# Two of four channel tiles of a causal convolution move from TensorE to ScalarE and GpSimd; a second set of attention buffers behind the last scan

## The chip, the core and the metric

One NeuronCore of a Trainium2 chip runs the whole program. The metric is the device time of one launch in microseconds (us). Three runs of the kernel before gave 4850.55, 4856.55 and 4857.78 us; their median is 4856.55 us.

## What is computed

For 8 sequences of 1024 tokens and 256 channels: a layer norm with a modulation, then a Mamba layer run forwards and backwards over the sequence with a gated residual, then a second norm with modulation and an attention layer whose q, k and v are mixtures of 16 experts. The part that the change touches is the convolution inside the Mamba layer: a depthwise causal convolution with 4 taps over 512 inner channels, followed by a SiLU, and after it the selective scan.

```python
xz = jnp.einsum('bld,ed->ble', x, Win);  u, z = jnp.split(xz, 2, axis=-1)
uc = jnp.pad(transpose(u), ((0, 0), (0, 0), (D_CONV - 1, 0)))
uc = conv_general_dilated(uc, convw, (1,), 'VALID', feature_group_count=D_INNER) + convb
u = silu(transpose(uc));  dt = softplus(dtr @ Wdt.T + bdt)
h = exp(dt * A) * h + dt * u * B          # for each of 16 states, token by token
y = sum_n h * C + u * D;   out = (y * silu(z)) @ Wout.T
...
probs = softmax(causal(q @ k.T / 8));  attn = probs @ v
out = sum_e (attn * rw[e]) @ o_proj[e]
```

## The kernel before

All arithmetic is float32. The 512 inner channels are 4 tiles of 128 partitions (j = 0 to 3). A sequence is worked through in 4 units s: forward first half, forward second half, backward first half, backward second half, each of 512 tokens. A unit has 16 states, so a sequence has 64 steps, and a step has 4 slots, one for each channel tile: 256 slots to a sequence. A loop turn is one sequence; the loop runs over the 8 sequences (a first turn, six steady turns, a last turn), with a prologue ahead of it and an epilogue behind it.

In each slot every engine has a fixed core of work (`core`, five functions of that name): GpSimd multiplies `dub` with a broadcast row of B into `binp` (L1448, ring of 4, two slots ahead), ScalarE forms the decay exp(A dt) into a PSUM bank `dec` (L1297, one slot ahead), VectorE runs the scan over 512 tokens into `hst` (L1673), TensorE transposes a finished state into `hT` (`turn`, L1073), and then VectorE adds it, times C, into `acc` (L1653) for three of four token tiles, while for the fourth ScalarE scales it (`weigh`, L1277) and TensorE sums it (L1081).

All other work is cut into pieces with a name, a unit and a tile, such as `V:1.2` (unit 1, tile 2), and a table written out by hand, `TABLE`, gives for each engine the pieces that it issues behind the core of each slot: 64 rows (one to a step) of 4 slots. A `+` is work for the next sequence, a `-` work for the one before (the attention layer runs one sequence behind the scans). Each engine works strictly in that order, and semaphores make it wait where another engine is late. The prologue issues the `+` pieces at once, the epilogue the `-` pieces, those of attention in the order that `alone` gives.

The pieces that the change touches:

- `U` projects one channel tile (TensorE, L894), and ScalarE evicts it with three tokens of history into one of two `upad` buffers (L1153 to L1156).
- `Va` and `V` are the convolution: four matmuls of a diagonal matrix `cdiag[:, j, k, :]` with `upad` shifted by k, summed in PSUM (L900; a float32 matmul shows as two records). ScalarE evicts the sum with the bias into `us` (`V`, L1161). `dg` makes the diagonals on GpSimd (L1385), once for each direction and tile, and `ddiag` with `dg:s.4` (L1390).
- `sl` is the SiLU on all of `us` (L1166), between two table loads. Then come `X`, `D`, `sp` (softplus, ScalarE), `ad` and `dm` (GpSimd, L1395 and L1400), which give `dtb` and `dub` for the unit's first scan.
- `p_pw`, `p_h`, `p_st2`, `p_pw2`, `p_base` are the first norm and modulation of the next sequence; `l_pw`, `l_h`, `l_T`, `l_sq`, `l_rn`, `l_lg`, `l_gt` those of the second, with the gating. `modulate` (L1358, L1360) is GpSimd's.
- `q` (64 pieces) are the expert projections, `S`, `E`, `PT`, `PV`, `M`, `OT`, `FOa`, `FO` the eight query tiles of attention: scores, exp, transpose, product with v, the spread over 16 experts on GpSimd (`M`, L1428), its transpose and the output projection. `prob`, `probT`, `mixed`, `attn`, `mxs` and `rsum` exist once; `probT` is taken twice in a tile, for the transposed probabilities and for the transposed `mixed`.

Of the kernel before, what the change touches and what calls it, by code (L numbers as in the profile page):

```python
# [14 lines left out]
ALU = mybir.AluOpType  # L15
# [39 lines left out]
BLAG = 2  # L55
BLEAD = 1
# [5 lines left out]
    "p_T": 4, "U": 16, "V": 16, "W": 16, "X": 4, "C": 4, "D": 16, "Z": 16, "yT": 16, "yo": 16,  # L62
# [8 lines left out]
def banks_of(stage, k):  # L71
# [29 lines left out]
 0| C:0 /  / W:0.3 / yT:3.0- yT:3.1-  # L101
 1|  / yo:3.0- / yT:3.2- / yo:3.1- yo:3.2-
 2| yo:3.3- / Y0:0 Z:0.0 / Va:1.0 /
 3|  / Z:0.1 V:1.0 /  / U:1.2
 4| Z:0.2 l_T.0- /  / l_T.1- / Va:1.1
 5|  / V:1.1 /  / l_T.2-
 6|  / l_T.3- Va:1.2 /  / l_lg-
 7|  / U:1.3 V:1.2 / Va:1.3 V:1.3 q.0- / q.1- q.2-
 8| Xa:1 X:1 / q.3- / q.4- / D:1.0
 9| W:1.0 / U:2.0 /  / D:1.1  # L110
10| U:2.1 / D:1.2 /  / q.5-
11| W:1.1 q.6- / q.7- D:1.3 /  / q.8-
# [48 lines left out]
60| V:0.3+ /  / U:1.0+ /
61| Xa:0+ X:0+ W:0.0+ D:0.0+ /  /  / D:0.1+ W:0.1+ yo:2.3
62| D:0.2+ W:0.2+ /  /  /
63| D:0.3+ / U:1.1+ /  /
ACT
 0|  / C:0 U:1.1 /  / W:0.3
 1|  /  /  / YE:3-
 2|  /  /  /
 3| l_n.0- / Z:0.0 /  /
 4| l_n.1- V:1.0 Z:0.1 /  / Z:0.2 / U:1.2  # L170
 5|  /  /  / l_T.0-
 6| l_T.1- V:1.1 / l_T.2- / l_T.3- l_sq- /
 7| U:1.3 / V:1.2 V:1.3 / l_ge- / sl:1
 8|  / X:1 /  /
 9| D:1.0 /  / U:2.0 W:1.0 / sp:1.0
10|  /  / D:1.1 U:2.1 / D:1.2
11| W:1.1 /  / sp:1.1 D:1.3 /
12| sp:1.2 /  /  /
13|  / W:1.2 /  /
14|  / C:1 /  /  # L180
15| sp:1.3 /  /  /
16| W:1.3 / Z:0.3 /  /
17|  / zs:0 / YE:0 /
18|  /  /  / V:2.0
# [32 lines left out]
51|  /  /  / OT.7- zs:2
52|  /  /  /
53|  /  / p_n.0+ /
54|  / Z:3.0 p_n.1+ / Z:3.1 / Z:3.2  # L220
55| p_xn.0+ Z:3.3 p_T.0+ / p_T.1+ /  / p_xn.1+
56| p_T.2+ /  / p_T.3+ /
57|  / U:0.0+ U:0.1+ /  / V:0.0+
58|  / U:0.2+ / zs:3 / V:0.1+
59|  /  / U:0.3+ V:0.2+ /
60|  / V:0.3+ / sl:0+ U:1.0+ /
61|  / X:0+ W:0.0+ / D:0.0+ sp:0.0+ / D:0.1+
62| W:0.1+ /  / sp:0.1+ / D:0.2+
63| sp:0.2+ /  / D:0.3+ / W:0.2+ sp:0.3+
POOL  # L230
 0| dm:0.3 /  /  / yo:2.3-
 1|  /  /  / yo:3.0-
 2|  / yo:3.1- / yo:3.2- / yo:3.3-
 3| l_pw- /  / l_h.0- /
 4| l_h.1- /  /  /
 5| l_h.2- /  /  / l_h.3-
# [48 lines left out]
54|  / p_h.0+ p_h.1+ p_h.2+ /  / p_pw2.0+ p_h.3+
55|  / p_pw2.1+ yo:2.1 /  /
56|  /  /  / p_base.0+
57| p_base.1+ /  /  /
58|  /  /  /
59| p_base.2+ /  /  /  # L290
60|  /  /  /
# [1432 lines left out]
```

## Time and profile before

| | us |
|---|---|
| median of three runs | 4856.55 |
| profiled execution | 4866.79 |
| its span, first to last instruction | 4864.0 |
| up to the first scan | 102.06 |
| from the last scan's start (4609.55) to the end | 254.4 |

| engine | busy us | share of the span |
|---|---|---|
| TensorE (PE) | 4260.7 | 88% |
| VectorE (DVE) | 4196.1 | 86% |
| GpSimd (POOL) | 3536.7 | 73% |
| ScalarE (ACT) | 2956.2 | 61% |

A turn of the steady loop takes about 571 us. Row boundaries in the turn of the fifth sequence, by the starts of its scans: row 0 at 2338.0 us, row 8 at 2416.3, row 32 at 2619.7, row 52 at 2801.0, row 60 at 2875.6, and the next turn at 2907.9. Busy times of one engine are unions, so two overlapping instructions count once; a "mean ns of one" is longer than the share of one in such a union.

### The profile page before, as it was taken

Reading aid. Unit: us, or ns where it says so; the run is one execution under the profiler, and the core shown is the slowest. Engines: PE = TensorE matmul, PEld = TensorE weight load, DVE = VectorE, ACT = ScalarE, POOL = GpSimd, SP = SyncE. Lnnn points to the kernel's source line nnn. Section 1 sums busy time; section 2 is a strip of 40 time slices with the busy share of each in tenths; the row PEclk is TensorE's granted clock in tenths of the full one; section 3 lists DMA queues with packets and bytes.
Section 4 is the critical chain, followed back from the end, with each engine's and each line's share of the span. In section 5 each row is a group of like instructions: output and inputs, shape, how many; then the busy total and the mean of one; then the engine's idle time right before and its main releaser. Section 6 shows DMA issues by size and latency. Waiting matters only on the chain. (4 is left out here: it accounts for less than half of the span.)

```text
span 4864.0 us, 72555 instructions
## 1 busy us (share of the span) xinstructions
PE 4260.7 (88%) x22704; PEld 3139.7 (65%) x22704; DVE 4196.1 (86%) x5936; ACT 2956.2 (61%) x5136; POOL 3536.7 (73%) x2993
## 2 busy tenths in 40 slices
PE   5777789998899888998899988998889988899786
PEld 2554457775677656775577756776567765677585
DVE  2888889988999989998899888998899988998841
ACT  4666665577655676666665676556765667556501
POOL 5777876789767896678776887668976688767611
PEclk7888899999999999999999999999999999999787
DMA  2111111211111111111111111111111111111110
GB/s 75 37 40 42 44 57 41 63 41 62 45 47 53 54 53 41 51 56 49 52 46 62 42 55 48 46 55 55 53 40 50 53 52 48 53 50 47 41 30 17
DMA packets 149157, 236.35 MB, mean 49 GB/s; under 512 B 19592, under 2 KB 70792, under 8 KB 147376
## 3 DMA queue, kind: packets, MB, share of 16 engines
q1 hardware_dynamic: 148784, 231.72, 15.3%
q8 instruction: 192, 3.15, 0.3%
q14 instruction: 181, 1.48, 0.1%
HBM read 205.40 MB, written 26.26 MB: 48 GB/s over the span
## 5 line engine op out<-in xcount | busy, mean ns | idle before, releaser
L1448 POOL TENSOR_TENSOR binp<-dub,brow 128x512 f32<-128x512 f32 x2048 | 2574.7, 1274 | 849.0 <-DVE hst L1673 694.4
L1297 ACT ACTIVATE dec<-dtb,aneg 128x512 f32<-128x512 f32 x2048 | 1398.0, 689 | 982.1 <-DVE hst L1673 974.9
L1073 PE MATMUL hT<-ident,hst 128*128 128x128 f32 x8192 | 1281.8, 286 | 354.7 <-DVE acc L1653 312.5
L1073 PEld LDWEIGHTS hT<-ident,hst 128*128 128x128 f32 x8192 | 983.1, 146 | 833.4 <-DVE hst L1673 450.7
L1673 DVE TENSOR_TENSOR_SCAN hst<-dec,carry,binp 128x512 f32<-128x512 f32 x1024 | 1292.1, 1276 | 153.0 <-ACT dec L1297 90.4
L1673 DVE TENSOR_TENSOR_SCAN hst<-dec,binp 128x512 f32<-128x512 f32 x1024 | 1232.8, 1218 | 176.5 <-POOL binp L1448 70.3
L1653 DVE SCALAR_TENSOR_TENSOR acc<-hT,ct,acc 128x512 f32<-128x512 f32 x1536 | 1125.4, 733 | 64.2 <-PE hT L1073 59.8
L1011 PE MATMUL side<-wexp,h2T 128*128 128x192 f32 x3800 | 715.5, 335 | 16.2 <-DVE bufh L1604 12.7
L1011 PEld LDWEIGHTS side<-wexp,h2T 128*128 128x128 f32 x3800 | 629.3, 195 | 50.5 <-DVE bufh L1604 26.7
L900 PE MATMUL side<-upad,cdiag 128*128 128x512 f32 x1024 | 478.7, 598 | 4.1 <-issue 3.1
L1277 ACT ACTIVATE wgt<-hT,ct 128x512 f32<-128x512 f32 x512 | 344.8, 673 | 24.0 <-PE hT L1073 23.1
L1604 DVE SCALAR_TENSOR_TENSOR bufh<-side,rw,bufh 128x192 f32<-128x192 f32 x890 | 325.8, 417 | 25.9 <-PE side L1011 25.9
L1081 PE MATMUL ysum<-ident,wgt 128*128 128x128 f32 x2048 | 318.9, 280 | 0.1
L955 PE MATMUL side<-xnT,win 128*128 128x512 f32 x512 | 268.1, 649 | 28.9 <-DVE yg L1522 17.0
L900 PEld LDWEIGHTS side<-upad,cdiag 128*128 128x128 f32 x1024 | 182.8, 192 | 171.0 <-issue 164.8
L894 PE MATMUL side<-xnT,win 128*128 128x512 f32 x512 | 271.4, 658 | 1.9 <-ACT xnT L1146 1.3
L1428 POOL TENSOR_TENSOR bufh<-attn,rw 128x1024 f32<-128x1024 f32 x64 | 121.7, 1902 | 200.8 <-DVE attn L1633 200.8
L1081 PEld LDWEIGHTS ysum<-ident,wgt 128*128 128x128 f32 x2048 | 250.0, 145 | 0.4 <-ACT wgt L1277 0.4
L982 PE MATMUL side<-wout,yg 128*128 128x256 f32 x1000 | 244.9, 391 | 0.5 <-DVE yg L1522 0.4
L982 PEld LDWEIGHTS side<-wout,yg 128*128 128x128 f32 x1000 | 190.3, 200 | 27.3 <-issue 5.0
L1395 POOL TENSOR_TENSOR dtb<-dtb,dub 128x512 f32<-128x512 f32 x128 | 163.1, 1274 | 58.4 <-ACT dtb L1201 58.3
L1161 ACT ACTIVATE us<-side,vecs 128x512 f32<-128x512 f32 x128 | 87.5, 683 | 143.1 <-PE side L900 142.7
(219 smaller groups left out, 4808.1 us busy)
## 6 DMA issues: line engine op xcount, KB each, us to landing
brow<-b_scratch SPq DMA_DIRECT2D x512, 256.0 KB, 3.2
wexp<-in_wqkv SPq DMA_DIRECT2D x64, 384.0 KB, 4.1
hyt<-partial_scratch SPq DMA_DIRECT2D x128, 128.0 KB, 2.9
bufx<-in_x SPq DMA_DIRECT2D x8, 1024.0 KB, 5.7
partial_scratch<-bufx SPq DMA_DIRECT2D x8, 1024.0 KB, 5.8
partial_scratch<-hyt SPq DMA_DIRECT2D x64, 128.0 KB, 1.8
wexp<-in_wo SPq DMA_DIRECT2D x8, 1024.0 KB, 5.2
out<-ft SPq DMA_DIRECT2D x64, 128.0 KB, 1.8
```

The costliest lines, as they stand in the source:

```text
L894: mm = pe.matmul(bk[0][:], win[back][:, k, j * P:(j + 1) * P], x[:, ::-1] if back else x, start=(k == 0), stop=(k == KD - 1))
L900: mm = pe.matmul(bk[0][:], cdiag[:, j, k, :], upad[:, j % 2, k:k + UL], start=(k == 0), stop=(k == NTAP - 1))
L982: mm = pe.matmul(bk[0][:, 0:D], yg[:, k % 2, j, :], wout[s // 2][:, j, :], start=(j == 0), stop=(j == J - 1))
L1011: mm = pe.matmul(bk[0][:, h * QW:(h + 1) * QW], h2T[:, k, t * P:(t + 1) * P], wq[:, g % 2, k, e * QW:(e + 1) * QW], start=(k == 0), stop=( ...
L1073: mm = pe.transpose(hT[hbank(q)][:, j * P:(j + 1) * P], hst[:, i % 2, j, t * P:(t + 1) * P], ident[:])
L1081: mm = pe.matmul(ysum[n][:, j * P:(j + 1) * P], wgt[:, (len(BACK) * i + n) % GRING, j * P:(j + 1) * P], ident[:], is_transpose=True, start ...
L1277: act.activation(wgt[:, g % GRING, :], hT[hbank(q)][:], ACT.Copy, scale=ct[:, s % 2, q % J, i % NS:i % NS + 1]).then_inc(s_wgt, 1)
L1297: act.activation(dec[r % DRING][:], dtb[:, s % 2, j, :], ACT.Exp, scale=aneg[s // 2][:, j, n:n + 1]).then_inc(s_dec, 1)
L1448: pool.tensor_tensor(binp[:, r % RING, :], dub[:, s % 2, j, :], brow[:, i % BROWS, :], ALU.mult)\
L1604: ins = dve.scalar_tensor_tensor(v, src, w, v, ALU.mult, ALU.add)
L1653: dve.scalar_tensor_tensor(v, hT[hbank(q)][:], ct[:, s % 2, t, n:n + 1], v, ALU.mult, ALU.add)\
L1673: dve.tensor_tensor_scan(hst[:, i % 2, j, :], dec[r % DRING][:], binp[:, r % RING, :], first, ALU.mult, ALU.add).then_inc(s_scan, 1)
```

## The change

Channel tiles 1 and 3 (`LOCAL`) are no longer convolved by TensorE; tiles 0 and 2 (`ONPE`) are as before. For a local tile ScalarE writes `us = w0*upad + bias` and three scaled copies `tap = wk*upad[k:]` into a ring of two buffers (`cA`, `cB`: four activations), and GpSimd adds the three to `us` (`cv`, six pieces to a unit). `sl` then waits for both. `U` waits, before it overwrites `upad`, for the taps of the local tile that lay there. `cdiag` is made for two tiles only.

Behind the last scan (the epilogue) the scan's buffers `hst`, `dtb`, `dub` serve as two sets of attention buffers (`room`), with `probT` and the transposed `mixed` apart, and `alone` gives an order in which tile i+1 starts before tile i ends. In the prologue and the epilogue alone, VectorE does the modulation in place of GpSimd. `TABLE` is new throughout, for all five engines; parts of it stand in the diff.

```diff
@@ TABLE @@
 PE
- 3|  / Z:0.1 V:1.0 /  / U:1.2
- 7|  / U:1.3 V:1.2 / Va:1.3 V:1.3 q.0- / q.1- q.2-
+ 3| l_T.0- Z:0.2 /  / l_T.1- / U:1.2
+ 4| l_T.2- / l_T.3- / l_lg- U:1.3 / q.0- q.1-
...
 ACT
- 6| l_T.1- V:1.1 / l_T.2- / l_T.3- l_sq- /
+ 3| Z:0.1 / l_n.1- / Z:0.2 l_T.0- / cA:1.1
+ 4|  / U:1.2 l_T.1- / l_T.2- l_T.3- l_sq- /
+ 5| cB:1.1 l_ge- U:1.3 /  /  /
...
-60|  / V:0.3+ / sl:0+ U:1.0+ /
-61|  / X:0+ W:0.0+ / D:0.0+ sp:0.0+ / D:0.1+
-62| W:0.1+ /  / sp:0.1+ / D:0.2+
-63| sp:0.2+ /  / D:0.3+ / W:0.2+ sp:0.3+
+60| U:0.3+ / cA:0.3+ /  / cB:0.3+
+61| V:0.2+ / sl:0+ /  / X:0+
+62| D:0.0+ W:0.0+ / sp:0.0+ D:0.1+ / sp:0.1+ /
+63| D:0.2+ W:0.1+ / U:1.0+ sp:0.2+ C:0+ / D:0.3+ / sp:0.3+
 POOL
- 3| l_pw- /  / l_h.0- /
- 4| l_h.1- /  /  /
- 5| l_h.2- /  /  / l_h.3-
+ 3| l_pw- / l_h.0- l_h.1- /  / l_h.2- l_h.3-
+ 4| cv:1.0 / l_rn- cv:1.1 /  /
...
-59| p_base.2+ /  /  /
-61| p_base.3+ / dg:0.4+ /  / yo:2.2
-62| ad:0.0+ / dm:0.0+ /  / ad:0.1+
-63|  / dm:0.1+ ad:0.2+ / dm:0.2+ / ad:0.3+
+58|  / p_base.0+ /  / cv:0.0+
+59|  /  / cv:0.1+ /
+60| cv:0.2+ / p_base.1+ / cv:0.3+ / cv:0.4+ cv:0.5+
+61|  /  /  / yo:2.2
+62| p_base.2+ /  /  /
+63| ad:0.0+ p_base.3+ / dm:0.0+ ad:0.1+ / dm:0.1+ ad:0.2+ / ad:0.3+ dm:0.2+
@@ alone @@
-    order = {"S": -4, "E": -3, "PT": 0, "PV": 3, "M": 4, "OT": 5, "FOa": 6, "FO": 6}
+    order = {"S": 0, "E": 4, "PT": 5.5, "PV": 8, "M": 8.4, "OT": 12, "FOa": 15.2, "FO": 16.5}
     ...sorted by 7 * tile + order
@@ program @@
+        def room(seg, i):
+            return (1, *heads) if seg != "epilogue" else (2, *tails[i % 2])
@@ scalar @@
+                held = 4 * s + j - 2
+                if held % J in LOCAL:
+                    need(act, s_tap, done(b, 12 * len(LOCAL), 3 * (len(LOCAL) * (held // J) + LOCAL.index(held % J)) + 2))
...
+            def weigh_tap(b, s, j, k):
+                g = 3 * (len(LOCAL) * s + LOCAL.index(j)) + k - 1
+                need(act, s_cv, done(b, 12 * len(LOCAL), g - CRING))
+                act.activation(tap[:, g % CRING, :], upad[:, j % 2, k:k + UL], ACT.Copy,
+                               scale=convw[s // 2][:, j, k:k + 1]).then_inc(s_tap, 1)
...
@@ gpsimd @@
+            def cv(b, s, k, *_):
+                g, j = 3 * len(LOCAL) * s + k, LOCAL[k // 3]
+                pool.wait_ge(s_tap, done(b, 12 * len(LOCAL), g))
+                if k % 3:
+                    pool.wait_ge(s_cv, done(b, 12 * len(LOCAL), g - 1))
+                pool.tensor_tensor(us[:, j, :], us[:, j, :], tap[:, g % CRING, :], ALU.add).then_inc(s_cv, 1)
@@ vector @@
+            def l_h(b, s, i, bk, tn, seg):
+                if seg == "epilogue":
+                    dve.wait_ge(s_ln, done(b, 2, i // 2))
+                    dve.wait_ge(s_modl, 16 * (b + 1))
+                    modulate(dve, b, i, modl, s_lh1, s_lh)
```

## Rows read from the trace of the kernel before

**Rows 1.** The page: busy time of each engine, share of the span, instructions.
```profile
PE 4260.7 (88%) x22704; PEld 3139.7 (65%) x22704; DVE 4196.1 (86%) x5936; ACT 2956.2 (61%) x5136; POOL 3536.7 (73%) x2993
```

**Rows 2.** Windows of one steady turn: rows 0-7, 8-31, 32-51, 52-59, 60-63.
```profile
core 0: us, PE busy (x) PEld busy (x) DVE busy (x) ACT busy (x) POOL busy (x), PEclk, DMA share, GB/s
2338.00:2416.00 78.00, 65.33 (x348) 47.68 (x348) 70.59 (x108) 46.36 (x94) 63.72 (x57) 0.96 0.15 43
2416.00:2620.00 204.00, 188.89 (x1072) 145.39 (x1071) 195.62 (x275) 123.53 (x207) 145.64 (x120) 0.98 0.16 51
2620.00:2801.00 181.00, 173.36 (x1010) 133.05 (x1011) 164.24 (x236) 117.62 (x208) 136.96 (x112) 1.00 0.16 50
2801.00:2876.00 75.00, 58.73 (x275) 38.28 (x275) 65.60 (x97) 51.25 (x90) 66.02 (x62) 0.95 0.17 53
2876.00:2908.00 32.00, 29.45 (x137) 17.43 (x136) 27.48 (x30) 29.68 (x47) 29.12 (x25) 0.95 0.21 71
```

**Rows 3.** Waits in that turn: total us, times, longest.
```profile
ACT us L1161 <- PE side L900: 16.9, 9, 3.8
...
DVE hst L1673 <- ACT dec L1297: 18.4, 14, 3.3
DVE hst L1673 <- POOL binp L1448: 6.0, 6, 2.2
DVE acc L1653 <- PE hT L1073: 5.2, 11, 1.1
```

**Rows 4.** The same windows for the convolution's matmuls (L900) alone, their sum.
```profile
sum 570.00, PE 59.53 PEld 22.61; mean PE 11.91 PEld 4.52
```

**Rows 5.** Groups by line, whole run: the operations nearest to those added and removed.
```profile
L1448 POOL TENSOR_TENSOR binp<-dub,brow 128x512 f32<-128x512 f32 x2048 | 2574.7, 1274 | 849.0 <-DVE hst L1673 694.4 <-DMA brow<-b_scratch 149.4
...
L1161 ACT ACTIVATE us<-side,vecs 128x512 f32<-128x512 f32 x128 | 87.5, 683 | 143.1 <-PE side L900 142.7
...
L1199 ACT ACTIVATE dtb<-dtb 128x512 f32<-128x512 f32 x128 | 79.9, 624 | 0.3
...
L1385 POOL TENSOR_TENSOR cdiag<-ident,convw 128x512 f32<-128x512 f32 x64 | 66.6, 1042 | 1.1 <-DVEq L1506 1.1
```

**Rows 6.** Single lines of VectorE: durations min/median/max in ns.
```profile
L1522 DVE TENSOR_TENSOR yg<-ybuf,sz x32: 681/1269/1631, 287.8 to 4622.8; 128x512 f32<-128x512 f32 x32
...
L1673 DVE TENSOR_TENSOR_SCAN hst<-dec,binp x1024: 1189/1218/1251, 102.1 to 4477.6; 128x512 f32<-128x512 f32 x171
```

**Rows 7.** Timeline of GpSimd where one turn passes into the next.
```profile
2322.34 1.27 POOL L1395 TENSOR_TENSOR dtb<-dtb,dub 128x512 f32<-128x512 f32 x1 [0.71 <-ACT dtb L1201]
...
2340.78 1.28 POOL L1400 TENSOR_TENSOR dub<-dtb,us 128x512 f32<-128x512 f32 x1
```

**Rows 8.** Timeline of the prologue: start us, us, engine and line.
```profile
26.08 4.03 POOL L1385 TENSOR_TENSOR cdiag<-ident,convw 128x512 f32<-128x512 f32 x4 [1.08 <-DVEq L1506]
30.07 1.26 POOL L1358 TENSOR_TENSOR bufh<-bufh,modp 128x512 f32<-128x512 f32 x1
...
46.29 2.07 ACT L1125 ACTIVATE h2T<-bufh,nmx,rsx 128x256 f32<-128x256 f32 x4 [1.30 <-POOL nmx L1329]
...
76.39 1.28 ACT L1166 ACT_TABLE_LOAD   x1
```

**Rows 9.** Timeline behind the last scan: GpSimd's modulation, its first and last of eight.
```profile
4635.59 1.26 POOL L1358 TENSOR_TENSOR bufh<-bufh,modl 128x512 f32<-128x512 f32 x1 [2.19 <-ACT bufh L1125]
...
4644.63 1.26 POOL L1360 TENSOR_TENSOR bufh<-bufh,modl 128x512 f32<-128x512 f32 x1
```

**Rows 10.** Windows of the attention tiles behind the last scan (columns as in rows 2).
```profile
4745.00:4853.00 108.00, 75.25 (x303) 57.46 (x303) 19.86 (x57) 19.52 (x42) 20.26 (x15) 0.77 0.03 9
```

**Rows 11.** The chain that ended last: first and last of eight spreads (L1428), one projection.
```profile
4748.24 1.91 POOL bufh L1428
...
4839.18 3.75 PE hT L1060 x8
...
4850.10 1.90 POOL bufh L1428
```

More of the change, by code:

```diff
@@ L217 @@
[L217 to L225, printed above, removed]
[L226 to L236 removed]
+ 2|  / Z:0.0 / l_n.0- V:1.0 /
@@ new lines @@
+ 3| Z:0.1 / l_n.1- / Z:0.2 l_T.0- / cA:1.1
+ 4|  / U:1.2 l_T.1- / l_T.2- l_T.3- l_sq- /
+ 5| cB:1.1 l_ge- U:1.3 /  /  /
+ 6|  / cA:1.3 /  /
+ 7| V:1.2 / cB:1.3 /  / U:2.0
+ 8|  /  / sl:1 /
+ 9|  / X:1 /  / D:1.0
+10| D:1.1 /  / sp:1.0 / D:1.2
+11|  / sp:1.1 /  /
+12|  / Z:0.3 / sp:1.2 / U:2.1
+13|  / zs:0 /  /
+14| C:1 / D:1.3 / W:1.0 W:1.1 /
+15| sp:1.3 / W:1.2 /  /
+16|  / W:1.3 /  /
+17|  /  /  / YE:0
+18|  / cA:2.1 /  /
+19| V:2.0 /  /  / cB:2.1
+20|  /  /  /
+21|  /  / U:2.2 /
+22| U:2.3 /  /  /
@@ new lines @@
+23| cA:2.3 /  / cB:2.3 /
+24|  /  / V:2.2 U:3.0 / Z:1.0
+25| U:3.1 / sl:2 /  /
+26| X:2 /  / D:2.0 / D:2.1
+27| sp:2.0 /  /  / W:2.0
+28| W:2.1 sp:2.1 /  /  / C:2
+29|  / D:2.2 / sp:2.2 /
+30| Z:1.1 /  / D:2.3 /
+31| W:2.2 / sp:2.3 / Z:1.2 /
+32|  / W:2.3 / Z:1.3 / zs:1
+33|  /  / YE:1 /
+34| cA:3.1 /  /  /
+35|  / V:3.0 / cB:3.1 /
+36| U:3.2 /  /  /
+37|  / a_T.0- a_T.1- a_T.2- a_T.3- / E.0- PT.0- /
+38| OT.0- /  / E.1- / PT.1-
+39| OT.1- / U:3.3 / E.2- /
+40|  / cA:3.3 / PT.2- /
+41| cB:3.3 V:3.2 /  / Z:2.0 /
@@ new lines @@
+16|  /  /  /
+17| q.21- yT:0.0 /  /  / q.22-
+18| yT:0.1 yo:0.0 /  /  /
+19|  /  / q.23- q.24- / q.25-
+20| yT:0.2 / q.26- yo:0.1 /  / q.27-
+21|  /  / q.28- /
+22| q.29- / q.30- / q.31- /
+23|  /  / yT:0.3 yo:0.2 q.32- /
+24|  /  /  /
+25|  / q.33- / q.34- /
+26|  /  /  /
+27| q.35- q.36- / q.37- / q.38- / q.39-
+28| q.40- / q.41- / q.42- /
+29|  /  / q.43- / q.44- yo:0.3
+30|  /  / q.45- /
+31| q.46- /  / q.47- /
+32| q.48- q.49- /  / q.50- / q.51-
+33| yT:1.0 q.52- / q.53- / yo:1.0 /
+34|  / q.54- /  / yT:1.1
@@ new lines @@
+35|  / q.55- /  / q.56-
+36| q.57- q.58- / yT:1.2 / yo:1.1 / q.59- q.60-
+37| q.61- / q.62- q.63- / S.0- PV.0- / yo:1.2
+38|  / S.1- /  / PV.1- FO.0-
+39| S.2- /  /  /
+40|  / FO.1- /  /
+41| PV.2- S.3- yT:1.3 /  /  /
+42|  /  /  / FO.2- PV.3-
+43| S.4- /  /  /
+44|  /  / FO.3- /
+45|  / PV.4- /  /
+46|  / S.5- / yo:1.3 /
+47|  /  /  / FO.4-
+48|  /  / PV.5- /
+49|  /  /  / S.6-
+50| FO.5- / PV.6- / S.7- /
+51|  / yT:2.0 / FO.6- / PV.7- yo:2.0
+52|  /  / FO.7- / yT:2.1
+53|  /  / p_st+ / yo:2.1
@@ L369 @@
  8|  /  /  /
  9|  /  /  /
-10|  /  /  /
-11|  / bl:0.1 /  / w_ld.2-
-12|  /  /  /
+10| bs:1 /  /  /
+11|  /  /  /
+12| bl:0.1 w_ld.2- /  /  /
 13|  /  /  /
@@ L468, in plan @@
         }
+    made = rows["DVE"]["prologue"][0]
+    for k in range(2):
+        at = next(i for i, p in enumerate(made) if p[0] == "p_st2" and p[3] == k)
+        made[at:at] = [p for p in rows["POOL"]["prologue"][0] if p[0] == "p_h" and p[3] // 2 == k]
+    at = next(i for i, p in enumerate(rows["DVE"]["epilogue"][0]) if p[0] == "l_lg")
+    rows["DVE"]["epilogue"][0][at:at] = [p for p in rows["POOL"]["epilogue"][0] if p[0] == "l_h"]
     home, turn = {}, 0
```

590 lines of the change are left out of this document (286 added, 304 removed).

## The prediction

> **What bounds the kernel now.** I read the page first. TensorE and VectorE are both near 87% over the whole span [rows 1], so the page alone does not say which of them the end waits for. The windows of one steady turn do. Cut at the table's rows, the turn of 570 us has VectorE busy 523.5 us (the sum of its column) and TensorE 515.8 [rows 2]. In rows 8 to 31 VectorE is busy 195.6 of 204 us, which leaves 8.4. In rows 32 to 51 TensorE comes to 173.4 of 181 and VectorE to 164.2: here TensorE is the tight one and VectorE loses 16.8. In rows 52 to 63, the passage into the next turn, VectorE loses 13.9 of 107 us while GpSimd is busy 95.1 and ScalarE 80.9. So the scan engine idles 46.5 us a turn, and that is all that a lighter TensorE can ever give back in a turn; the scans, read-outs and expert additions are untouched.
>
> Who ends that idle time is in the waits of the turn: ScalarE's decays 18.4 us, GpSimd's inputs 6.0, TensorE's transposed states 5.2 in front of a read-out [rows 3]. The first of these is partly TensorE's doing, because ScalarE works in order, stands 16.9 us a turn in front of a convolution eviction until the matmuls are through [rows 3], and cannot form a decay meanwhile.
>
> Outside the loop stand 102 us before the first scan and 254 us behind the last one's start.
>
> **The convolution in the loop.** The taps cost TensorE 59.5 us a turn [rows 4]; half go, 29.8 us, and TensorE falls from 515.8 to 486 of 570, 85%. ScalarE loses 8 evictions a turn at 0.683 and gains 32 activations from SBUF to SBUF. No row has a scaled copy of that kind; the nearest is the exp from SBUF into SBUF, 0.624, and the upper bound the eviction's 0.683 [rows 5]. I take 0.624: +20.0 - 5.5 = +14.5 us a turn, to 383 of 570 (up to +16.4 by the bound). GpSimd gains 24 additions a turn of two 128x512 operands, at the 1.274 of its own product of the same form, and loses 4 diagonals at 1.042 [rows 5]: +30.6 - 4.2 = +26.4, from 441.5 to 468, 82%. No engine's total passes VectorE's 523.5, so the averages allow a gain; what decides is how the pieces fall.
>
> I go by the five stretches of rows 2, with the table's pieces counted into them.
> - Rows 8 to 31: two local tiles less, 7.5 us for TensorE, and expert pieces spread earlier (the new table begins q at row 4, not at 7). VectorE's 195.6 stays. Of the 8.4 idle I take 6 back: -6. Ends 0 and -8.4.
> - Rows 32 to 51: TensorE 173.4 - 7.4 = 166 and VectorE 164.2. Neither can pass the other by much and both still have gaps: 181 becomes 174, -7. Ends 0 and -15 (all but what TensorE itself needs).
> - Rows 52 to 59: two additions come in and two base pieces (four instructions) leave for later, so GpSimd stays at or under its 66 of 75 [rows 2]. 0, with ends -3 and +3.
> - Rows 60 to 63: against the gain. GpSimd's list here is 16 inputs, four additions, three base pieces (two instructions each), seven of ad and dm, one 128x256 addition: 33 instructions of 1.24 to 1.27 and a short one, 42 us, where the stretch takes 32 and GpSimd is busy 29.1 [rows 2]. Before, ad and dm start at 2322.3 and end at 2342.1, interleaved one to one with the inputs [rows 7]; now they stand in one row behind a base piece. The inputs may run up to four slots ahead, which buys some 4 us. I take +5; ends 0 (the delay is taken out of waits for ScalarE, which is as late there) and +10.
> - Rows 0 to 7: l_pw and all four l_h stand in row 3: the eight instructions of l_h alone are 10.2 us [rows 9] beside four inputs of 1.27, against some 7 us of scans and read-outs in that row, and l_rn in row 4 now waits for ScalarE's squares with two inputs queued behind it. VectorE loses 7.4 of 78 us in this stretch already [rows 2], and part of that is the same chain, met earlier. I take +4; ends -4 and +10.
>
> The sum is -4 us a turn, 570 to 566. The first and the last turn lack part of these pieces; I count seven turns: -28 us. The new wait of U for the taps, and of the taps for the additions, stand in ScalarE's order with decays behind them; they are hidden as long as GpSimd is less than a row late, and cost a VectorE stall of the same length when it isn't. That is in the +5 and in the upper ends.
>
> **The prologue.** GpSimd makes four diagonals, 4.03 us, before its first modulation at 30.07, and the second half's norm is applied at 46.29 [rows 8]. With VectorE modulating, the four diagonals are no longer ahead of it, and its eight products and sums cost about 0.68 each (its own product of two SBUF operands, at its shortest, 681 ns [rows 6]), not 1.27. Two groups of four instructions make 5 us less, and some 2 more for the start: 7 us, if the modulation rows have landed by 28 us; 5 if not. Then two tiles less on TensorE against ScalarE and GpSimd working beside it before the SiLU's table load at 76.39 [rows 8]: I take 5 for that. The chain behind the SiLU gets `U:1.0` and `C:0` into its middle, 2 us. Sum -10, ends -3 and -14.
>
> **Behind the last scan.** The modulation runs from 4635.59 to 4645.9, 10.3 us [rows 9]; ScalarE, which feeds it, is faster than that, and VectorE needs eight times 0.68, 5.5 us: -5. The eight attention tiles go in series today: from the first spread at 4748.24 to the last at 4850.10 are 101.9 us for seven tiles [rows 11], in a stretch where TensorE is busy only 75.25 of 108 at a granted clock of 0.77 [rows 10]. With two sets of buffers, the product with v, the spread (1.9) and its transpose of tile i+1 no longer wait for the projection of tile i, about 6 us [rows 11]; TensorE's own work becomes the bound: 75.25 x 101.9/108 = 71 us, and some 1 us a tile of handing over, 78. That is -24, less 2 for the start: -22. Ends -10 (half the tiles still in series) and -33 (no gaps, at a better clock).
>
> **Sum.** -28 - 10 - 5 - 22 = -65 us against the profiled execution's own 4866.8 us (span 4864.0 and 2.8 around it), 4801.8. That execution lies 10.2 above the median of the runs, so the median to expect is 4792.
>
> **A rule that speaks against it.** VectorE's product of two SBUF operands takes 1269 ns at the median in the loop and 681 at its shortest, behind the scans where GpSimd is nearly idle; the scans, with `dec` in PSUM, stay between 1189 and 1251 [rows 6]. So some operations of VectorE are held up by a busy GpSimd and the scans are not. The Trainium skill says so too (GPSIMD Engine Reference, Key points): the two engines share their SBUF interfaces, and contend when VectorE has two SBUF inputs or is in a two-port mode. By that rule alone, one could expect 192 new additions to hold up VectorE each time; by the rows the scans and read-outs, which read PSUM, are exempt.
>
> **Rivals.**
> 1. *The lighter TensorE frees more than the passage costs.* Most of the 18.4 us of waits for decays go with the 16.9 us that ScalarE waits for taps, and rows 60 to 63 cost nothing. For it: those two numbers. Against it: table loads and the SiLUs lie in the same waits. -15 a turn, -105 and -37: 4715. Chance 0.20.
> 2. *GpSimd's crowded rows become the bound.* Rows 60 to 63 and row 3 cost 10 each, and the middle gives back 6: +14 a turn, +98 - 37: 4918. It decides from about +5.5 a turn on, where the fixed 37 us are used up. For it: 42 us of work in a 32 us stretch. Against: a third of GpSimd's waits in the turn would have to vanish first. A milder form, +1 to +5, ends between 4827 and 4857. Chance 0.12 for the slow end, 0.11 for the mild one.
> 3. *Each new addition holds up VectorE*, from 681 to 1269 ns, 192 x 0.59 = +113: 4905. It needs an operation with two SBUF inputs beside every one; there are under 30 a turn. Chance 0.03.
> 4. *The buffers behind the last scan don't do what is said*: VectorE, which now also has the scores of tile i+2 in front of tile i+1's product, keeps the tiles in series. Then 4814 instead of 4792, and up to 4840 with a loop that stays even. Chance 0.07.
>
> **How the numbers follow.** My forecast, 4792 with the loop between -10 and +1 a turn (4750 to 4827), has a chance of 0.47. The range reaches down to the middle of rival 1 and up to where rival 2 begins to decide: 4725 to 4875. Leaving out the low half of rival 1 and most of rivals 2 and 3 leaves out 0.2. About 0.2% (9.7 us) is what a measurement of this kernel can tell from no change. Faster by more than that: 0.47 + 0.20 + half of the mild form of 2 + most of 4, 0.76 in all. Within it: 0.09. Slower: 0.15.
>
> **What would show it.** In the profile after: L900's successor with 512 records and 30 us a turn; 192 additions near 1.27 and 256 activations near 0.62; a steady turn of 566; VectorE's busy time unchanged, its waits for decays smaller in rows 8 to 51, and its waits for GpSimd's inputs larger in rows 60 to 3; the first scan near 92; from the last scan's start to the end some 227 us, with spreads about 11 us apart. Wrong would be: a turn over 571, an activation well over 0.68, additions that make the scans longer, or spreads still 14 us apart.

## The result, and the profile after

The changed kernel takes 4826.5 us (median of 4 runs, 4822.7 to 4829.0) where the kernel before takes 4857.2 beside it: ratio 0.9941, interval 0.9925 to 0.9957. That is 31 us faster; 65 were forecast. (The table below compares the two profiled executions, whose spans differ by 38.7, since that of before lies 10 us above its median.) The time lies in the range and the sign is right, but the loop went the other way: the gain comes from the two ends alone, and more of it than forecast.

| span, us | before | after | change | forecast |
|---|---|---|---|---|
| first scan starts | 102.1 | 94.5 | -7.6 | -10 |
| first turn | 523.9 | 515.0 | -8.9 | -4 |
| steady turn, mean of six | 571.4 | 576.3 | +4.9 (six: +29) | -4 (six: -24) |
| last turn | 554.8 | 555.3 | +0.5 | 0 |
| last scan's start to the end | 254.4 | 202.9 | -51.5 | -27 |

The page of the changed kernel, busy time of each engine: the loads are what was worked out.

```profile
PE 4068.5 (84%) x22192; PEld 3074.9 (64%) x22192; DVE 4213.2 (87%) x5952; ACT 3074.1 (64%) x5328; POOL 3714.5 (77%) x3137
```

Its groups by line over the whole run (inputs, additions, taps left on TensorE), and the scaled copies in two lists of single lines (min/median/max ns):

```profile
L1519 POOL TENSOR_TENSOR binp<-dub,brow 128x512 f32<-128x512 f32 x2048 | 2577.0, 1277 | 458.5 <-DVE hst L1762 386.7
...
L1459 POOL TENSOR_TENSOR us<-us,tap 128x512 f32<-128x512 f32 x192 | 245.1, 1276 | 109.3 <-ACT tap L1209 107.7
...
L934 PE MATMUL side<-upad,cdiag 128*128 128x512 f32 x512 | 244.1, 600 | 0.3 <-DVE ytmp L1600 0.3
```

```profile
L1217 ACT ACTIVATE us<-upad,vecs,convw x64: 797/801/821, 54.0 to 4431.4; 128x512 f32<-128x512 f32 x64
...
L1209 ACT ACTIVATE tap<-upad,convw x192: 701/708/729, 54.8 to 4437.5; 128x512 f32<-128x512 f32 x192
```

Windows of one steady turn, cut at the same rows and with the same columns as in [rows 2]:

```profile
2340.00:2431.00 91.00, 73.86 (x369) 56.10 (x368) 74.23 (x118) 48.79 (x104) 70.94 (x63) 0.85 0.15 44
2431.00:2623.00 192.00, 171.97 (x1007) 133.63 (x1006) 189.68 (x261) 128.27 (x210) 152.28 (x125) 0.99 0.16 50
2623.00:2806.00 183.00, 169.14 (x997) 131.44 (x995) 167.13 (x240) 124.21 (x216) 143.07 (x117) 0.99 0.15 48
2806.00:2881.00 75.00, 54.73 (x266) 38.76 (x266) 64.97 (x96) 50.59 (x88) 66.21 (x64) 0.86 0.18 56
2881.00:2915.00 34.00, 30.07 (x143) 18.50 (x142) 28.12 (x30) 30.92 (x51) 33.62 (x29) 0.95 0.22 68
sum 575.00, PE 499.77 PEld 378.42 DVE 524.12 ACT 382.78 POOL 466.12; mean PE 99.95 PEld 75.68 DVE 104.83 ACT 76.56 POOL 93.22
```

Read it against [rows 2] by VectorE's idle time (length less busy). Rows 8 to 31 give back the 6 us that were forecast (8.4 to 2.3). Rows 32 to 51 keep theirs (16.8 to 15.9), though TensorE now has 14 us to spare there. Rows 0 to 7 grow from 7.4 to 16.8. TensorE lost 32 matmuls a turn, taken as 29.8 us of work, but its busy time falls by only 16. Its granted clock is 0.85 in rows 0 to 7 and 0.86 in rows 52 to 59, where it was 0.96 and 0.95, so that its other work takes longer there. That comes mainly with the new order and not with the fewer matmuls, as two runs below show.

The waits of that turn, total us, times, longest:

```profile
DVE acc L1742 <- PE hT L1112: 10.8, 13, 2.6
...
DVE hst L1762 <- ACT dec L1362: 9.4, 8, 4.3
DVE hst L1762 <- POOL binp L1519: 9.1, 12, 1.9
...
ACT bufh L1164 <- POOL nmx L1394: 7.0, 2, 6.8
```

Against [rows 3], the scans' waits for decays halve, 18.4 to 9.4, and ScalarE's long waits for taps are gone, as forecast. In their place VectorE waits 9.1 for inputs (6.0 before) and 10.8 in front of read-outs (5.2 before).

Behind the last scan: the window of the eight attention tiles, and the first and last spread (L1499) in GpSimd's timeline, to be held against [rows 10, 11].

```profile
4752.00:4815.00 63.00, 56.23 (x295) 44.38 (x296) 19.34 (x56) 19.24 (x42) 19.56 (x14) 0.92 0.04 14
```

```profile
4756.05 1.90 POOL L1499 TENSOR_TENSOR dtb<-dub,rw 128x1024 f32<-128x1024 f32 x1 [95.36 <-DVE dub L1722]
...
4812.96 1.90 POOL L1499 TENSOR_TENSOR dtb<-dub,rw 128x1024 f32<-128x1024 f32 x1 [4.61 <-DVE dub L1722]
```

The spreads stand 8.1 us apart (56.9 us for seven) where they stood 14.6 apart, and the clock is 0.92 instead of 0.77.

### The profile page after: what moved, and what is told of

It reads as the page before. It is cut to its first block and busy times, and to the rows that moved or that the text cites. A ratio compares the mean times of both kernels' runs of the same rounds, so it can differ in the third digit from the quotient of the medians.

```text
span 4825.3 us, 72039 instructions
## 1 busy us (share of the span) xinstructions
PE 4068.5 (84%) x22192; PEld 3074.9 (64%) x22192; DVE 4213.2 (87%) x5952; ACT 3074.1 (64%) x5328; POOL 3714.5 (77%) x3137
## 5 line engine op out<-in xcount | busy, mean ns | idle before, releaser
L1112 PE MATMUL hT<-ident,hst 128*128 128x128 f32 x8192 | 1303.8, 289 | 416.3 <-DVE acc L1742 379.2
L1112 PEld LDWEIGHTS hT<-ident,hst 128*128 128x128 f32 x8192 | 994.7, 148 | 880.2 <-DVE hst L1762 494.4
L1762 DVE TENSOR_TENSOR_SCAN hst<-dec,binp 128x512 f32<-128x512 f32 x1024 | 1228.8, 1212 | 176.6 <-POOL binp L1519 106.4
L1762 DVE TENSOR_TENSOR_SCAN hst<-dec,carry,binp 128x512 f32<-128x512 f32 x1024 | 1287.8, 1271 | 74.3 <-ACT dec L1362 34.7
L1689 DVE SCALAR_TENSOR_TENSOR bufh<-side,rw,bufh 128x192 f32<-128x192 f32 x890 | 320.2, 406 | 14.6 <-PE side L1045 14.6
L1459 POOL TENSOR_TENSOR us<-us,tap 128x512 f32<-128x512 f32 x192 | 245.1, 1276 | 109.3 <-ACT tap L1209 107.7
L928 PE MATMUL side<-xnT,win 128*128 128x512 f32 x512 | 260.8, 637 | 10.8 <-DVE bufh L1689 6.1
L934 PE MATMUL side<-upad,cdiag 128*128 128x512 f32 x512 | 244.1, 600 | 0.3 <-DVE ytmp L1600 0.3
L1499 POOL TENSOR_TENSOR bufh<-attn,rw 128x1024 f32<-128x1024 f32 x56 | 106.4, 1900 | 120.9 <-DVE attn L1722 120.9
L1468 POOL TENSOR_TENSOR dub<-dtb,us 128x512 f32<-128x512 f32 x128 | 163.3, 1276 | 0.1
```

Of the source, the lines that this page charges most:

```text
L928: mm = pe.matmul(bk[0][:], win[back][:, k, j * P:(j + 1) * P], x[:, ::-1] if back else x, start=(k == 0), stop=(k == KD - 1))
L1112: mm = pe.transpose(hT[hbank(q)][:, j * P:(j + 1) * P], hst[:, i % 2, j, t * P:(t + 1) * P], ident[:])
L1689: ins = dve.scalar_tensor_tensor(v, src, w, v, ALU.mult, ALU.add)
L1762: dve.tensor_tensor_scan(hst[:, i % 2, j, :], dec[r % DRING][:], binp[:, r % RING, :], first, ALU.mult, ALU.add).then_inc(s_scan, 1)
```

## The experiments

All ratios are against the kernel before, in runs beside it. "Turn" is the mean of the six steady turns, from scan start to scan start.

**Loop and ends apart.** First the old loop with the new ends (the table of before besides):

```diff
-LOCAL = (1, 3); ONPE = (0, 2); PER["V"] = 8
+LOCAL = (); ONPE = (0, 1, 2, 3); PER["V"] = 16
```

> The table of before, all four tiles convolved on TensorE, and only the ends changed: VectorE modulates in prologue and epilogue, two sets of attention buffers behind the last scan. Theory 'ends' (the whole gain of the change lies outside the steady loop): turns as before, 571 us; the first scan 3 to 5 us earlier than 102; from the last scan's start to the end 203 us in place of 254, and the total 4857 - 55 = about 4802 us, below the changed kernel's 4826. Rival 'tail needs the new loop' (the shorter tail came from what the new order leaves behind it): the tail stays above 225 and the total above 4820.

4793.0 us, ratio 0.9875 (0.9855 to 0.9894), turn 569.8, first scan at 95.5, 201.3 us from the last scan's start. Then the new loop with the old ends (the modulation on GpSimd too):

```diff
-            return (1, *heads) if seg != "epilogue" else (2, *tails[i % 2])
+            return (1, *heads)
-    order = {"S": 0, "E": 4, "PT": 5.5, "PV": 8, "M": 8.4, "OT": 12, "FOa": 15.2, "FO": 16.5}
+    order = {"S": -4, "E": -3, "PT": 0, "PV": 3, "M": 4, "OT": 5, "FOa": 6, "FO": 6}
```

> The changed kernel with its ends put back: one set of attention buffers and the old order behind the last scan, GpSimd modulates everywhere. Theory 'ends': turns of 576 us, tail 254, first scan near 99, total 4826 + 51 + 5 = about 4880, which is slower than before. Rival 'loop gains in the timed runs': total under 4857.

4888.3 us, ratio 1.0067 (1.0049 to 1.0084), turn 577.5. The two parts add up: -63.5 and +31.8 make -31.7, and the whole change measures -30.7. So the ends are worth 64 us, the loop's change costs 32, and the old loop with the new ends beats both kernels.

**The modulation apart.** The changed kernel with the modulation on GpSimd again, buffers kept:

```diff
-                    modulate(dve, b, i, modp, s_ph1, s_ph)
+                    modulate(pool, b, i, modp, s_ph1, s_ph)
```

> The changed kernel, with the modulation ahead of the first scan and behind the last put back on GpSimd; buffers and order of the tail stay. It parts the ends' gain. The prediction gave VectorE's modulation 7 us in the prologue and 5 in the tail. Theory 'as predicted': first scan from 94.5 to 100 to 103, tail from 203 to 207 to 210, 4834 to 4843. Theory 'GpSimd's fewer free us in the prologue were the rest': first scan stays within 2 us of 94.5, 4826 to 4832.

4838.8 us, first scan at 97.4 (94.5 changed), tail 207.8 (202.9). Behind the last scan the modulation on VectorE is worth 4.9 us, as forecast; in the prologue 2.9, not 7. That holds beside the new convolution: with all taps on TensorE (the old loop with the new ends) the first scan comes 6.6 us earlier than before, 95.5 for 102.1. VectorE's timeline in the changed kernel:

```profile
29.26 0.69 DVE L759 TENSOR_TENSOR bufh<-bufh,modp 128x512 f32<-128x512 f32 x1 [5.78 <-DMA modp<-mod_scratch]
```

It is free at 23.5 and waits for the rows to land. An earlier start was not to be had: GpSimd, with two diagonals ahead of it instead of four, starts at 28.64 in the run above. The rows land between 28.2 and 29.8 us in these runs, so that the first scan can differ by 1 to 2 us without any cause in the kernel.

**The clock behind the last scan.** The kernel before, with throwaway matmuls where TensorE waits, three ahead of OT's wait and two ahead of FOa's, in the epilogue alone:

```diff
             def OT(b, s, i, bk, tn, seg):
+                    for _f in range(3):
+                        pe.matmul(bk[0][:], ident[:], wo[:, 0:2, :], start=True, stop=True)
                 need(pe, s_mix, done(b, 8, i))
```

> The kernel before, with matmuls that compute nothing put where TensorE waits behind the last scan: in each attention tile three (128x512) ahead of the wait for the mixed heads and two ahead of the wait for their transposed copy, thrown away. One buffer each, old order. Theory 'the clock': TensorE waits less, is granted more than 0.77 there, and the eight projection matmuls (3.75 us) fall towards 2 us, so that the tiles, 14.6 us apart, come 12 to 14 us apart in spite of the added work; end 0 to 20 us earlier, 4837 to 4857. Theory 'only the second buffers and the new order shorten the tail': added work stands in the chain or does nothing, tiles 14.6 to 18 us apart, 4857 to 4885, and the matmuls stay at 3.75 us whatever the granted clock.

4844.5 us, ratio 0.9977 (0.9967 to 0.9986); 241.7 us from the last scan's start instead of 254.4. Its window of the tiles; then the first half of the projection by line, first in the kernel before and then here; then one tile's two runs of filler in the timeline:

```profile
4740.00:4833.00 93.00, 86.56 (x369) 56.83 (x367) 18.39 (x51) 19.06 (x39) 19.70 (x15) 0.98 0.03 10
```

```profile
L1060 PE MATMUL side<-wexp,bufx 128*128 128x256 f32 x48 | 22.3, 647 | 9.6 <-issue 7.2 <-ACT bufx L1253 2.4
```

```profile
L1067 PE MATMUL side<-wexp,bufx 128*128 128x256 f32 x56 | 13.2, 379 | 0.0
```

```profile
4776.47 2.84 PE L1053 MATMUL dec<-wexp,ident 128*128 128x512 f32 x6
...
4780.02 1.88 PE L1063 MATMUL side<-wexp,ident 128*128 128x512 f32 x4
```

(L1053 is the filler ahead of the transposes, L1063 that ahead of the projection.) Each tile has 4.7 us of useless matmuls more (two runs of 2.84 and 1.88) and yet comes 13.1 us after the last one, not 14.6. The clock is 0.98, and a projection matmul takes 379 ns where the same group took 647 in the tail before. So theory "the clock" holds: in the old tail TensorE was slow because it kept pausing, about three times a tile for 0.5 to 3.5 us, and ran most of the projection at the lower of its two levels, 1.2 GHz instead of 2.4 (from 4779 to 4782 us the granted clock is 0.50); [rows 11] shows it as 3.75 us for eight. The Trainium skill says this as a rule (TensorE: Matmul & The Clock Gate, What's actually happening): the gate is set by how busy the engine has recently been. The trace agrees, 0.77 with the pauses and 0.98 with them filled.

**What relief of TensorE is worth.** In the old order, with 24 matmuls a turn fewer (tiles 1 and 3 get one matmul each):

```diff
+                if j % 2 == 0:
                     taps(s, j, bk, (0, 1))
```

> The kernel before, in its own order and with its own ends, but tiles 1 and 3 are convolved with their first tap alone (three of the four taps of these tiles are left out of the computation): TensorE loses 24 matmuls a turn, some 22 us, and nobody gets other work. It bounds what relief of TensorE can bring in the old order. The prediction's reading (rows 8 to 51 give back 13 us of 30 us of relief, some 9 of 22): turn 571 to about 562, 4794. Theory 'relief is worth little' (VectorE's 523 us and the chains set the turn): turn 568 to 571, 4835 to 4857. Rival of the prediction 'a lighter TensorE frees more': turn 556 or less, 4750.

4821.7 us, ratio 0.9928 (0.9908 to 0.9949), turn 566.2. Its window of rows 0 to 7:

```profile
2303.00:2381.00 78.00, 62.15 (x330) 45.49 (x331) 70.59 (x109) 46.87 (x96) 64.19 (x57) 0.94 0.14 45
```

Relief gives 5.2 us a turn in the old order, a little over half of what the prediction's reading gives. The figure is good to about 1.5 us: two other profiles of the old loop show turns of 570.3 (the filler run) and 569.8 (the new ends), not 571.4, and the one-tap profile is 12 us shorter than the median of its runs. In rows 32 to 63 the three profiles of the old loop agree to 0.4 us and the one-tap run is 4.9 shorter, so that is where the relief is. In the new order, with the 32 matmuls put back beside the real ones:

```diff
+                for k in range(NTAP):
+                    pe.matmul(bk[0][:], cdiag[:, ONPE.index(j), k, :], upad[:, j % 2, k:k + UL], start=True, stop=True)
                 taps(s, j, bk, (0, 1))
```

> The changed kernel, but TensorE runs the four tap matmuls of tiles 0 and 2 once more ahead of the real ones, into the same bank, and throws the first result away: TensorE gets back the 32 matmuls a turn (some 30 us) that the change took from it, all else stays (4826 us, steady turn 576). Theory 'relief is worth little here' (the loop goes by VectorE and by chains of waits; TensorE's spare time only lowered its granted clock, 0.85 in rows 0 to 7 and 0.86 in rows 52 to 59): the turn rises by 0 to 5 us, 4826 to 4861, and the granted clock of those rows rises again. Theory 'the relief is real and the new order eats more': the turn rises by 10 us or more, over 4896, since TensorE with 530 us of work in a turn of 576 is near the bound again.

4951.4 us, ratio 1.0198 (1.0182 to 1.0213), turn 591.6: 15.3 us a turn more. "Relief is worth little" falls. With these matmuls in the new order the turn is 20 us longer than before. They stand ahead of the real ones, so each of the evictions behind them also comes later; the run does not part that from the load.

The two runs also settle the clock. With 24 matmuls fewer in the old order it is 0.94 in rows 0 to 7 and 0.95 in rows 52 to 59, about as in two profiles of the old loop with all matmuls (0.96 and 0.93, 0.95 and 0.95); with the 32 put back in the new order it is 0.89 and 0.87. So the fall comes mainly with the new order and not with the fewer matmuls.

**Additions and copies.** The additions cut to 8 columns, then the scaled copies of taps 1 to 3 too:

```diff
-pool.tensor_tensor(us[:, j, :], us[:, j, :], tap[:, g % CRING, :], ALU.add)
+pool.tensor_tensor(us[:, j, 0:8], us[:, j, 0:8], tap[:, g % CRING, 0:8], ALU.add)
```

> The changed kernel, with the 192 additions of the convolution cut to 8 columns each (so in tiles 1 and 3 nearly all columns get the first tap alone, the rest of the addition is left out of the computation); count, place and waits of the additions stay. GpSimd loses some 1.2 us times 24, 28 us a turn. Theory 'chains and order, not GpSimd's load or its shared path to memory': turn within 2 us of 576, 4812 to 4840, and VectorE's busy sum of 524 a turn stays. Theory 'GpSimd's load': the additions of rows 3 to 7 and 40 to 42 stand in the way of the pieces behind them, turn 566 to 570, 4757 to 4785. Theory 'each addition holds up VectorE': VectorE's busy sum falls by over 5 us a turn and the turn with it.

4813.0 us, turn 575.9 (0.3 less, and at most 1 less, since this profile lies 5 us above the median of its runs), rows 0 to 7 at 87.8 instead of 91.9, what follows gives it back. The first scan starts at 90.4, not 94.5. GpSimd has 25 us a turn less to do and VectorE's busy time stays at 524.4 a turn. So neither GpSimd's load nor a hold-up of VectorE is the cost in the loop.

```diff
-act.activation(tap[:, g % CRING, :], upad[:, j % 2, k:k + UL], ACT.Copy, scale=...)
+act.activation(tap[:, g % CRING, 0:8], upad[:, j % 2, k:k + 8], ACT.Copy, scale=...)
```

> The changed kernel, with both the scaled copies of taps 1 to 3 and the additions cut to 8 columns each (in tiles 1 and 3 nearly all columns get the first tap alone, the rest is left out of the computation). Now ScalarE and GpSimd have about their old work, VectorE its 524 us, TensorE its relief of 30 us a turn, and only the new order of the rows is left of the loop's change. In the old order a relief of 22 us gave 571.4 to 566.2. Theory 'the new order costs the turn': in spite of the relief the turn stays at 572 to 576 and rows 0 to 7 at 86 to 90, 4790 to 4826. Theory 'ScalarE's and GpSimd's added work costs it': the turn falls to that of the old order with relief, 564 to 568, 4740 to 4770.

4801.7 us, ratio 0.9883 (0.9863 to 0.9903), turn 573.0. This run tells most, because its engines have nearly the loads of the one-tap run in the old order. The sums of the windows of one turn, one-tap run first:

```profile
sum 566.00, PE 499.41 PEld 373.20 DVE 523.63 ACT 368.40 POOL 441.31; mean PE 99.88 PEld 74.64 DVE 104.73 ACT 73.68 POOL 88.26
```

```profile
sum 574.00, PE 497.38 PEld 377.73 DVE 523.30 ACT 374.25 POOL 441.73; mean PE 99.48 PEld 75.55 DVE 104.66 ACT 74.85 POOL 88.35
```

TensorE, VectorE and GpSimd are alike to 2 us, ScalarE has 6 us more and the weight loads 4.5, and the turn is 6.8 us longer. What remains between them is the order of the pieces, and in it the shortened copies and additions, which keep their places and their waits. The waits of VectorE in rows 32 to 63, one-tap run first:

```profile
DVE hst L1677 <- ACT dec L1301: 9.9, 10, 2.3
DVE hst L1677 <- POOL binp L1452: 4.7, 4, 2.2
```

```profile
DVE acc L1742 <- PE hT L1112: 8.6, 9, 2.9
DVE hst L1762 <- ACT dec L1362: 3.8, 6, 1.5
```

In the new order VectorE waits 6.1 us less for decays and 2.2 less for inputs there, but 7.1 more for TensorE's transposed states (11.7 for 4.6) and some 5 more for pieces of the attention. The mean lengths over six turns, by stretch:

| rows | before | old order, one tap | new order, short | changed |
|---|---|---|---|---|
| 0-31 | 283.2 | 282.8 | 282.5 | 284.8 |
| 32-51 | 181.4 | 179.1 | 181.6 | 182.6 |
| 52-59 | 74.6 | 73.5 | 75.0 | 75.2 |
| 60-63 | 32.3 | 30.8 | 33.9 | 33.6 |
| turn | 571.4 | 566.2 | 573.0 | 576.3 |

From left to right: relief -5.2, new order +6.8, the added work +3.3 (copies 3.0, additions 0.3). By the medians of the runs, less what their two ends differ by, an estimate of the order's cost is 5 a turn rather than 7: 4801.7 less 4821.7, plus 59.6 for the ends (first scan and tail), over eight turns. It costs nothing up to row 31; its 7 us lie in rows 32 to 63, though the relief in that run is of 32 matmuls and not of 24.

**The norm and the gate, put back.** Rows 0 to 7 looked like the place, so the chain was first put back to its old rows 3 to 10:

```diff
 ACT
- 2|  / Z:0.0 / l_n.0- V:1.0 /
- 3| Z:0.1 / l_n.1- / Z:0.2 l_T.0- / cA:1.1
+ 2|  / Z:0.0 / V:1.0 /
+ 3| Z:0.1 l_n.0- /  / Z:0.2 / cA:1.1
...
```

> The changed kernel, with the chain of the second norm and the gate (its normalising copies, modulation, transposes, logits, gate, and the eleven first pieces of the read-out behind it) put back from rows 2 to 5 to the rows 3 to 10 that they had before; convolution and all else as changed. Theory 'the packed chain': rows 0 to 7 fall from 91.8 to some 80 us, and of the 12 the turn keeps 6 to 10: turn 566 to 570, 4757 to 4785. Theory 'the engines' loads': the chain only moves its wait to later rows, turn 574 to 578, 4812 to 4840. Theory 'the new convolution's own chain collides with the later gate' (copies and additions now lie in rows 3 to 7 as well): turn over 580, over 4850.

4919.6 us, ratio 1.0137 (1.0118 to 1.0156), turn 588.8. The window of rows 0 to 7 of one turn:

```profile
2377.00:2476.00 99.00, 73.00 (x324) 55.02 (x323) 68.36 (x108) 49.49 (x105) 73.08 (x64) 0.78 0.15 40
```

In the mean rows 0 to 7 take 96.6 and rows 8 to 31 take 200.0, with the clock down to 0.78 in the former. The turn is that of the third theory, a collision with the new convolution's own chain; the run itself shows only that VectorE waits 12.2 us in rows 0 to 7 for inputs (5.8 in the changed kernel) and 11.5 in front of read-outs (2.6). Then only its first step, the normalising copies, half a row later:

```diff
 ACT
- 2|  / Z:0.0 / l_n.0- V:1.0 /
- 3| Z:0.1 / l_n.1- / Z:0.2 l_T.0- / cA:1.1
+ 2|  / Z:0.0 / V:1.0 /
+ 3| Z:0.1 l_n.0- /  / Z:0.2 / l_n.1- cA:1.1 l_T.0-
```

> The changed kernel, with only the first step of the second norm moved: ScalarE's normalising copies l_n.0 and l_n.1 go from the third slot of row 2 and the second of row 3 to the first and the last of row 3, TensorE's first transposes l_T.0 and their copy follow by half a row. In the changed kernel ScalarE reaches l_n.0 in the very slot in which VectorE makes the statistics, stands there 6.75 us, and the decays queued behind it come late: VectorE waits 4.3 us a turn for them in row 3, 2.3 for TensorE. Theory 'the norm chain packed too tight': that wait goes and what is behind it is not late by as much, rows 0 to 7 from 91.9 to 88 to 90, turn 572 to 575, 4798 to 4818. Theory 'the chain is late anyway' (statistics, GpSimd's modulation and additions share the rows): row 4 takes what row 3 gives, turn 575 to 578, 4819 to 4840, or slower as the run with the whole chain put back.

4847.5 us, ratio 0.9982 (0.9974 to 0.9991), turn 579.1. Waits of ScalarE and VectorE in rows 0 to 7, changed kernel and then this one:

```profile
ACT bufh L1164 <- POOL nmx L1394: 6.8, 1, 6.8
DVE hst L1762 <- POOL binp L1519: 5.8, 5, 1.9
...
DVE hst L1762 <- ACT dec L1362: 4.3, 1, 4.3
```

```profile
ACT us L1203 <- PE side L934: 6.6, 1, 6.6
...
DVE hst L1762 <- POOL binp L1519: 5.3, 4, 2.1
...
DVE hst L1762 <- PE hT L1112: 5.0, 3, 3.2
...
DVE hst L1762 <- ACT dec L1362: 3.7, 2, 2.3
```

The 6.8 us for which ScalarE stands in front of the second norm are gone, but it now stands 6.6 us in front of the piece ahead of them, the convolution's eviction. The scans' wait for decays only falls from 4.3 to 3.7, and they get 5.0 us of waits for TensorE. That the later end of the chain up to the gate makes these is my reading; the run does not show it apart. Taking a visible stall away moved it and cost 2.8 us a turn.

**Two runs that mix things.** The new order with all taps on TensorE as pieces of their own, and the old order with copies and additions where the evictions had been:

```diff
 PE
-19|  / q.24- / yT:0.2 q.25- /
+19|  / q.24- Va:2.1 V:2.1 / yT:0.2 q.25- /
...
-23| Va:2.2 / V:2.2 /  / U:3.0
+23| Va:2.2 / V:2.2 Va:2.3 V:2.3 /  / U:3.0
```

> The new table and the new ends, but all four tiles convolved on TensorE (their pieces put a few slots ahead of the evictions, which stand where the scaled copies stood). Theory 'order' (the turn got longer because the norm and gating chain is packed into rows 2 to 5): rows 0 to 7 stay near 91 us and the turn is no shorter than 576, rather 580 to 590 with TensorE's 30 us back. Rival 'engines' (the scaled copies and additions made the turn longer): the turn falls to 571 or less.

5099.4 us, ratio 1.0499, turn 612.3.

```diff
 ACT
-20| V:2.1 /  /  /
+20| cA:2.1 / cB:2.1 /  /
 POOL
-20|  /  /  /
+20| cv:2.0 / cv:2.1 / cv:2.2 /
```

> The table of before with tiles 1 and 3 moved to ScalarE and GpSimd in the places where their evictions stood, and the new ends. Theory 'order': with the norm and gating chain spread as before, rows 0 to 7 stay near 78 us and the turn falls below 571, to about 560 to 568; total about 4800 less 20 to 60. Rival 'engines': the turn is 576 or longer, since the additions hold up the inputs of the scan; total 4830 or more.

5012.7 us, ratio 1.0322, turn 599.0. (In the same way for the other tiles; in the second the SiLU stands one or two slots later.) Both turns are far longer than either theory had in mind; only the open bounds (576 or more) hold. The waits of one turn of each, the new order first:

```profile
DVE acc L1741 <- PE hT L1112: 41.1, 22, 5.3
...
ACT us L1203 <- PE side L934: 28.1, 8, 6.0
```

```profile
DVE hst L1762 <- ACT dec L1362: 33.9, 24, 4.9
POOL us L1459 <- ACT tap L1209: 21.4, 6, 5.7
```

Pieces placed a slot or two behind what they wait for stop their engine, and decays and transposes queue behind. These runs don't separate order from load, since my placing is a cost of its own. An estimate of it is 20 to 30 us a turn: 612.3 against 591.6 in the run with the taps twice, 599.0 against 571.4 before. Whether TensorE's rotation of banks, which shifts with every piece, has a part in it is not shown. The run with the taps twice and the one with short copies come nearer to it.

## Why the prediction was right and wrong

- **The loads: right but for one.** Additions 1276 ns for 1274, 512 tap records and 30 us a turn, VectorE 524.1 for 523.5, GpSimd 466 for 468. "I take 0.624" for the scaled copies was outside its own bound of 0.683: they take 708 and 801 ns. ScalarE's total, 382.8, is as forecast, 383, by luck: with 0.71 and 0.80 a copy it would be 386, but records of successive activations overlap by up to 0.1 us, and a busy time counts that once. The Trainium skill prices this (ScalarE: Activation LUTs, What ACT_TABLE_LOAD costs): each per-partition pointer operand adds some 93 ns. The trace agrees, 93 between one (708) and two (801); the exp that I took as nearest has neither.
- **"Rows 8 to 31: -6": right as a reading, wrong as a gain.** VectorE's idle time there fell by 6. But those rows also got shorter because expert pieces moved into rows 0 to 7, where 9 us of idle time appeared. Rows 0 to 31 together cost 1.6 us a turn more.
- **"Rows 32 to 51: -7": the step that failed, by 8 us a turn.** I gave VectorE's 16.8 idle us there to a tight TensorE. The one-tap run takes that tightness away and gets 2.3, nearly all of it from the waits for decays (5.9 us before, 2.9 there). The rest stands, at transposed states (4.6 and 4.0), attention pieces (2.5 and 3.6) and inputs (2.5 and 2.5): the three waits at row 48 alone come to 4.4 us, with or without the taps. The new order has 1.3 for decays and 0.3 for inputs there, and trades them for others: row 37, where the first attention tile is packed, loses 3.8 (0.3 before), rows 50 and 51 lose 4.4 (2.7 before). The measured change of these rows is +1.2.
- **"Rows 60 to 63: +5" and "rows 0 to 7: +4"**: +1.3 and, for rows 0 to 31 as a whole, +1.6. The place of rival 2 was wrong: GpSimd is busy 33.6 of 34 us in rows 60 to 63, yet cutting its additions short saves 0.3 us a turn. Its mild form, +1 to +5 a turn, has the loop's size by another cause.
- **Rival 1** is refuted by the one-tap run: 24 matmuls fewer gain 5 us a turn in the old order, in proportion 7 for 32 (an estimate), not 15. **Rival 3** is refuted: the scans' means stay at 1212 and 1271 ns, and VectorE's busy time is the same with short additions. It had 113 us for the additions.
- **The prologue: -10 forecast, -7.6 measured.** The modulation was forecast at 7, or 5 if its rows land late. It is 6.6 with the old convolution (102.1 to 95.5) and 2.9 or 4.7 with the new one (97.4 and 99.2, two runs with it on GpSimd, to 94.5). The new convolution was put at -3 here and gives only 1.0 (95.5 to 94.5): the relief is there, since with the matmuls put back the first scan starts 5.3 later (99.8), but with the additions cut short it starts 4.1 earlier (90.4), a term that the forecast left out.
- **Behind the last scan: the term "75.25 x 101.9/108 = 71 us" was mis-sized.** The modulation's -5 and the handing over (7 forecast, about 6 measured) held. But TensorE's own work is 56.23 x 56.9/63 = 51 us, since the 71 had been read at a granted clock of 0.77, which the pauses caused that the buffers remove. That alone is 20 of the 21 us by which the attention tiles beat the forecast (-45 for -24). The lower end, -33, named the better clock and did not follow it through. **Rival 4** is refuted.

The errors have opposite signs: the turns together came 49 us worse than forecast (+21 for -28, by the first table), the part behind the last scan 24 better. Either alone would have left the time in the wide range too (an estimate from 4792: 4841 and 4768); that it lies closer to the forecast than the loop's error is luck. Of the prediction's own signs of being wrong two came: a turn over 571 (576.3) and an activation well over 0.68 (0.80).

**Still open**: which pieces of rows 32 to 63 cost the order's 7 us a turn. Row 37, the wait of 2.1 us for in_x in row 53 and the read-outs of row 57 are where the trace shows idle time; no run moved them one by one, nor the short copies and additions apart from the order.

## What to carry to other kernels

Run the parts of a change apart first: here one part gains 64 us, the other costs 32, and their sum looks like a modest success. Idle time of the bounding engine in a stretch where another engine is nearly full is not that engine's doing until the waits of just that stretch say so. And a duration read at a low granted clock must be re-read at the clock that the change will bring: TensorE, fed without pauses, was also the faster for it here.

## What the runs showed that was not expected

- Adding 4.7 us of useless matmuls to each attention tile made each tile 1.4 us faster: clock 0.77 to 0.98, eight projection matmuls from 3.75 us to about 1.9.
- An order can lower the clock too: it fell from 0.96 to 0.85 in rows 0 to 7 with the new order and 32 matmuls fewer, stayed at 0.94 with 24 fewer in the old order, and came back only to 0.89 with the 32 put back.
- A matmul's worth depends on where it stands: 32 put back in the new order, ahead of the real ones, cost 15.3 us a turn; 24 taken out of the old one gave 5.2.
